# Four-layer GNN: one group's source rows fetched row by row by SyncE in the two graph passes

**Trace summary.** One profiled execution on the slowest core, in us unless ns is written; L12 is line 12 of the kernel. 1 busy time (PEld: TensorE's weight loads), 2 busy tenths in 40 slices (PEclk: granted clock), 3 DMA queues, 4 the chain that ended last, 5 costly groups with the idle time before them and its releaser, 6 DMA issues.

```text
span 3522.0 us, 52138 instructions
## 1 busy us (share of the span) xinstructions
PE 2563.5 (73%) x15364; PEld 1971.8 (56%) x15364; DVE 2068.8 (59%) x4219; ACT 1556.1 (44%) x3919; POOL 2363.2 (67%) x2449
## 2 busy tenths in 40 slices
PE   3498898864444468888678888567777785777777
PEld 3476676443444446666555565356666664666665
DVE  5265555633332257777567777447777674677777
ACT  2466665510000054444254444346666534666662
POOL 1777777067777737777667777277777727777773
PEclk9988777955555579999879999769999887898997
DMA  5533433222112122222132222176666617666661
GB/s 105 91 84 83 83 81 66 108 88 53 52 52 53 52 69 62 62 63 59 44 90 62 63 62 56 56 210 185 179 182 181 173 44 212 177 182 185 177 179 31
DMA packets 351654, 360.72 MB, mean 102 GB/s; under 512 B 125198, under 2 KB 274389, under 8 KB 351381
## 3 DMA queue, kind: packets, MB, share of 16 engines
q0 software_dynamic: 89600, 211.77, 22.8%
q1 hardware_dynamic: 255638, 143.69, 15.7%
q10 hardware_dynamic: 6148, 1.93, 0.3%
HBM read 327.08 MB, written 30.26 MB: 101 GB/s over the span
## 4 chain that ended last, share of the span: by engine, by line
POOL 40%; PE 29%; issue 16%; DVE 8%; DMA 4%; ACT 2%; SPq 1%; ACTq 1%; DVEq 0%; POOLq 0%
POOL gathered_rows L532 25%; PE QX L1366 17%; POOL gathered_rows L549 15%; PE NU L1366 7%; PE MTB L1366 3%; DMA gathered_rows<-key_value_rows,src_index 2%; DVE gathered_rows L834 1%; ACT normed_block L656 1%; DVE sums_transposed L834 1%; DVE messages L834 1%; PE MID L1366 1%; ACTq L601 1%; DMA gathered_rows<-gcn_rows 1%; DMA open_tiles<-end_ahead_penalty 0%; PE MTB L1399 0%
## 5 line engine op out<-in xcount | busy, mean ns | idle before, releaser
L532 POOL DMA_INDIRECT gathered_rows<-key_value_rows,src_index x832 | 815.6, 980 | 294.4 <-issue 251.8
L549 POOL DMA_INDIRECT gathered_rows<-gcn_rows,src_index x720 | 684.1, 950 | 301.2 <-issue 213.6
L834 DVE TENSOR_TENSOR sums_transposed<-sums_transposed,NU 128x512 f32 x624 | 425.2, 681 | 709.3 <-PE NU L1366 707.3
L1366 PE MATMUL NU<-gathered_rows 128*128 128x128 f32 x2496 | 493.2, 336 | 348.0 <-DMA gathered_rows<-relation_rows,src_relation_index 272.3
L1366 PEld LDWEIGHTS NU<-gathered_rows 128*128 128x128 f32 x2496 | 451.0, 242 | 400.0 <-issue 334.6
L532 POOL DMA_INDIRECT gathered_rows<-gat_rows,src_index x416 | 404.9, 973 | 195.0 <-issue 123.4
L549 POOL DMA_INDIRECT gathered_rows<-relation_rows,src_relation_index x416 | 398.6, 958 | 142.8 <-issue 126.5
L794 ACT ACTIVATE gathered_rows<-iota_window,dst_in_window_by_edge 128x128 f32<-128x128 f32 x832 | 264.8, 389 | 439.9 <-PE NU L1366 436.2
L1366 PE MATMUL NU<-edge_node_onehot,messages 128*128 128x128 f32 x2496 | 452.4, 311 | 9.2 <-DVE messages L834 8.7
L1366 PE MATMUL MTB<-edge_node_onehot,edge_factors 128*8 128x128 f32 (+1 forms) x2496 | 416.8, 294 | 6.1 <-DVE extra_sums_transposed L834 6.0
L1366 PEld LDWEIGHTS NU<-edge_node_onehot,messages 128*128 128x128 f32 x2496 | 407.2, 222 | 24.2 <-issue 15.7
(11 more groups left out here) (294 smaller groups left out, 4206.4 us busy)
## 6 DMA issues: line engine op xcount, KB each, us to landing
query_window<-query_rows SPq DMA_DIRECT2D x832, 66.0 KB
dst_in_window_row<-dst_in_window SPq DMA_DIRECT2D x156, 256.0 KB
gathered_rows<-key_value_rows,src_index POOLq DMA_INDIRECT x832
relation_rows<-gathered_rows SPq DMA_DIRECT2D x25, 512.0 KB, 2.6
gathered_rows<-gcn_rows,src_index POOLq DMA_INDIRECT x720, 2.5
dst_in_window_row<-src_place_and_block SPq DMA_DIRECT2D x28, 256.0 KB, 4.8
gathered_rows<-gat_rows,src_index POOLq DMA_INDIRECT x416
query_window<-gat_target_scores SPq DMA_DIRECT2D x416, 2.0 KB
```

Of the source, the lines that this page charges most:

```text
L532: pool.indirect_dma_start(out=rows_of(a, s)[:, t, :], out_offset=None, in_=a["table"], in_offset=bass.IndirectOffsetOnAxis(ap=srcI[:, TPG ...
L549: pool.indirect_dma_start(out=linear_rows(p["k"], k)[:, t, :], out_offset=None, in_=p["table"], in_offset=bass.IndirectOffsetOnAxis(ap=p[" ...
L834: return dve.tensor_tensor(o, x, y, op)
L1366: return pe.matmul(o, l, r, start=start, stop=stop)
```

**Starting point.**

| what | value |
|---|---|
| time, median of 3 | 3536.64 us (3533.01 to 3540.58) |
| profiled execution: time, span | 3523.76 us, 3522.0 us |
| PE busy | 2563.5 us (73%) |
| POOL (GpSimd) busy | 2363.2 us (67%), 2449 instructions |
| DVE busy | 2068.8 us (59%) |
| ACT busy | 1556.1 us (44%) |
| chain that ended last | POOL 40%, PE 29%, issue 16%, DVE 8%, DMA 4% |
| of it, the graph and relation gathers (line 549) | 15% |

**Computes.**

```python
x = x + gat(layernorm_relu(x))                 # layer 0: attention
x = x + relational(layernorm_relu(x))          # layer 1: rows of one of 8 relations
x = x + _L2_gnn_ref(layernorm_relu(x), ...)    # layer 2, below
x = x + transformer_convs(layernorm_relu(x))   # layer 3: two attention layers

def gcn_conv(x, src, dst, W, b, n_nodes):
    h = x @ W.T
    deg = jax.ops.segment_sum(ones, dst, num_segments=n_nodes)
    dinv = jnp.where(deg > 0, jax.lax.rsqrt(deg), 0.0)
    norm = dinv[src] * dinv[dst]
    msg = h[src] * norm[:, None]
    return jax.ops.segment_sum(msg, dst, num_segments=n_nodes) + b

h = gcn_conv(h, src, dst, W1, b1, n)           # graph pass 1
h = jax.nn.relu(graph_layernorm(h, g1, be1))
h = gcn_conv(h, src, dst, W2, b2, n)           # graph pass 2
return jax.nn.relu(graph_layernorm(h, g2, be2))
```

**Modification.** In both graph passes group 100 leaves GpSimd's list. SyncE loads the group's 512 row numbers into one partition once, waits for them, and reads them four at a time into registers. With each number it issues one DMA of one row (512 bytes) out of the table into one partition of four tiles that the graph passes don't use otherwise. It does so in batches of 40 rows, one batch after each load of positions for a picked group. In pass 1 the load of the row numbers stands ahead of the reload of the table. In pass 2 SyncE first waits until TensorE has used group 100 of pass 1. TensorE waits for four semaphores at group 100. Semaphore names that aren't used are removed.

```diff
+    SYNC_GROUP, SYNC_ROWS = 100, 40
...
+        def by_sync(p, k):
+            return p > 0 and k == SYNC_GROUP
+
+        FETCHED = [(p, k) for p in range(3) for k in range(NG) if not by_matmul(p, k) and not by_sync(p, k)]
...
+        SYNC_TILES = [Fs, Bs, Ms, M2s]
+        src_row = pe8[0:1].rearrange("p a b c -> p (a b c)").bitcast(i32)
...
+            def rows_by_number(p, r0, r1):
+
+                for r in range(r0, r1, 4):
+                    numbers = load_values(sp, src_row[:, r:r + 4], f"src_row_{p}_{r}", 4, N - 1)
+                    for i in range(4):
+                        t, e = divmod(r + i, P)
+                        sp.dma_start(SYNC_TILES[t][e:e + 1, :], gcn_d[ds(numbers[i], 1), :]).then_inc(S[f"sync_rows{t}"], 16)
+
             def picked_inputs(p, n):
 
                 tables_stored(n)
+                if p == 1:
+                    sp.dma_start(src_row, A["src"][SYNC_GROUP * SPAN:(SYNC_GROUP + 1) * SPAN].unsqueeze(0)
+                                 ).then_inc(S["src_row_loaded"], 16)
+                    sp.wait_ge(S["src_row_loaded"], 16)
+                else:
+                    sp.wait_ge(S["rows_used"], NG + SYNC_GROUP + 1)
                 sp.dma_start(table_rows, gcn_d.rearrange("(b p) d -> p b d", p=P)).then_inc(S["table_reloaded"], 16)
                 for q, (_, k) in enumerate(PICKED[PICKS * (p - 1):PICKS * p]):
...
                     sp.dma_start(drow_sb[:, done % 2, :].rearrange("p (a e) -> p a e", a=2),
                                  srow_d[:, k * SPAN:(k + 1) * SPAN].unsqueeze(0).broadcast_to([P, 2, SPAN])
                                  ).then_inc(S[f"place_in{done % 2}"], 16)
+                    rows_by_number(p, min(q * SYNC_ROWS, SPAN), min((q + 1) * SYNC_ROWS, SPAN))
...
-                    if by_matmul(p["k"], k):
+                    if by_matmul(p["k"], k) or by_sync(p["k"], k):
                         continue
...
+                    elif by_sync(p["k"], k):
+                        for t in range(TPG):
+                            pe.wait_ge(S[f"sync_rows{t}"], 16 * P * p["k"])
...
-                        last = mm(NU[k % 2][:, ds(off[t], P)], linear_rows(p["k"], k)[:, t, :], Sl[:, k % GPC, t, :],
+                        rows = SYNC_TILES[t][:] if by_sync(p["k"], k) else linear_rows(p["k"], k)[:, t, :]
+                        last = mm(NU[k % 2][:, ds(off[t], P)], rows, Sl[:, k % GPC, t, :],
                                   t == 0, t == TPG - 1)
```

More of the change, by code:

```diff
@@ L255, in gnn_stack_kernel @@
             spans_ready offsets_ready offsets_read consts_ready edges_zeroed edges_loaded dst_copied pads_stored dst_loaded x_zeroed x_loaded
-            weights_in1  lanes_ready lanesT_ready  drow_stored pen_stored pen_loaded idx_ready
+            weights_in1  lanes_ready lanesT_ready  pen_stored pen_loaded idx_ready
             wT_ready wT_used wmul_ready prep_done src_ready
@@ L259, in gnn_stack_kernel @@
             k_used ex_used ex_ready rows_used
-            drow_in0 drow_in1 st_ready expand_done prod_done qwe_kept
+            drow_in0 drow_in1 st_ready expand_done qwe_kept
             alpha_ready xT_ready scans_ready rows_ready rowscan_ready cols_ready M_ready MT_ready am_ready
@@ L264, in gnn_stack_kernel @@
             gcn_pre_psum gcn_pre_used
-            blk_copied fin_psum fin_used ext_psum  deg_psum deg_sqrt
-            gsum_psum gsum_ready gsq_ready gsqrt_done gcn_done    out_stored0  xo_ready
+            fin_psum fin_used ext_psum  deg_psum deg_sqrt
+            gsum_psum gsum_ready gsq_ready gsqrt_done    out_stored0  xo_ready
             numT_ready  hT_all deg_ready
-            src_turned src_split_ready src_rows_stored table_reloaded part1_ready rest_ready parts_ready
+            sync_rows0 sync_rows1 sync_rows2 sync_rows3 src_row_loaded src_turned src_split_ready src_rows_stored table_reloaded part1_ready rest_ready parts_ready
             place_in0 place_in1 place_ready src_onehot_ready picked_psum picked_rows""".split()
@@ L315, in by_matmul @@
             return p > 0 and k % TURN == TURN - 1
-        FETCHED = [(p, k) for p in range(3) for k in range(NG) if not by_matmul(p, k)]
+        def by_sync(p, k):
+            return p > 0 and k == SYNC_GROUP
+        FETCHED = [(p, k) for p in range(3) for k in range(NG) if not by_matmul(p, k) and not by_sync(p, k)]
         FETCH_NO = {pk: q for q, pk in enumerate(FETCHED)}
@@ L325, in pick_no @@
             return TPG * PICK_NO[p, k] + t
+        SYNC_TILES = [Fs, Bs, Ms, M2s]
+        src_row = pe8[0:1].rearrange("p a b c -> p (a b c)").bitcast(i32)
+        assert (SYNC_GROUP + 1) * SPAN <= E and SYNC_GROUP % TURN != TURN - 1
         def linear_rows(p, k):
@@ L329, in linear_rows @@
                 return picked
+            if by_sync(p, k):
+                return None
             q = FETCH_NO[p, k] % LRING
```

**Effect.** New time over old: 0.9946, so faster.

| | before | after |
|---|---|---|
| time, median | 3538.6 us (3533.0 to 3541.2, 4 executions) | 3519.3 us (3515.7 to 3521.0, 4 executions) |
| profiled execution: time, span | 3523.8 us, 3522.0 us | 3518.8 us, 3516.8 us |

The ratio is 0.9946, with a 95% interval of 0.9929 to 0.9963: the changed kernel is faster, by 19.3 us of medians where 8.6 were forecast. The two traces differ by 5.2 us only. The profiled execution of the kernel before, at 3523.8 us, was 9 to 17 us shorter than its four timed ones; that of the changed kernel, at 3518.8 us, lies among its own.

The account below looks back on a forecast made before the run. GpSimd's unpausing gathers were taken to set the end of each graph pass. From 3536.6 us, 10.0 came off for the gathers and 1.5 was added for slower ones, giving 3528 us, within 3521 to 3538.

Parts of the forecast that it names:

- 5.0 us a pass reach the end: End of each graph pass: groups 101 to 103 gathered 5.0 us earlier, group 100 found waiting; 10.0 us gained over two passes.
- SyncE has room: SyncE in the graph passes: 0.51 us a row, 20 us per 40-row batch in a 30 us period; positions still in time.
- 1 to 2 us lost to slower gathers: GpSimd's gathers: the added transfers slow them, taking 1 to 2 us off the gain; 1.5 us in the sum.
- the transfers would bring every gather to 980 ns: Rival, GpSimd's gathers: 980 ns against 950, 21 us lost against 10 won, about 3548 us; chance of slower 0.11.
- Row numbers first delay the picks by 2 us, which is hidden: Pass 1: table reload and TensorE's picks about 2 us later, hidden by TensorE's roughly 3 us waits at the end.
- the first term of the sum: Whole kernel: its time before the change, taken as 3536.6 us, from which the gain was subtracted.

**Why the prediction was right in its main mechanism and wrong in its time.**

**The main cause.** The kernel got faster because GpSimd issues eight gathers fewer, and in a graph pass it is GpSimd's last gathers for which TensorE waits at the end. GpSimd gathers without a pause, 1.25 us for each 128 rows, and four gathers are 5.0 us. Measured from the first gather to the last matmuls, the two passes took 910.0 us before, and 901.0 and 899.6 us in two executions of the changed kernel. With the group's gathers left out and nothing fetched in their place they took 899.1 us, and with a second group left out 889.6 us. That is about 5 us a group and pass, from the end of the pass or from its middle (4.2 to 5.5 for the one from the end, 4.5 and 5.0 for the one from the middle).

**"5.0 us a pass reach the end": right.** The forecast was that group 100 would be waiting for TensorE, that the gathers of the last three groups would come 5.0 us earlier, and that all of it would reach the end of the pass, 10.0 us in two passes. The traces gave 9.0 and 10.4 us. In pass 1 of the first, TensorE waited only 0.8 us for group 101, and still 3.7 and 4.0 us for the two groups behind it: GpSimd's last gathers still decided the end.

**"SyncE has room": right.** A row was put at 0.51 us from the attention layers' window loads, and took 0.56 us: a batch of 40 takes 22 us of a period of 30 us. Little room is left: SyncE also loads the positions for the groups that TensorE picks, and its waits ahead of these loads fell from 335.9 to 35.6 us in pass 1.

**"1 to 2 us lost to slower gathers": wrong, there was no such cost.** The forecast took this term off the gain without a row to work it out from. With SyncE's transfers running beside all gathers, the 720 gathers took 684.1 us, the same as without them, and the time didn't change (ratio 1.0002, 0.9989 to 1.0015). It was also feared that the transfers would bring every gather to 980 ns, the mean in the attention layers, and cost 21 us; here the mean stayed at 950 ns. What makes it 980 ns in the attention layers was not tested. The Trainium skill, "DMA: Bandwidth & Descriptors", section "SWDGE vs HWDGE vs iDMA", says that transfers issued from GpSimd and from SyncE feed different queues inside each DMA engine, which takes them in turn. The trace agrees as far as it goes: it lists GpSimd's and SyncE's transfers in two queues, q0 and q1, and the 1024 single rows left GpSimd's mean gather at 950 ns; no run here shows how a DMA engine takes the queues in turn.

**"Row numbers first delay the picks by 2 us, which is hidden": right.** The table reload is issued 1.4 us later. TensorE is through with group 99 of pass 1 at 435.6 to 436.7 us after the first gather in the three traces in which SyncE loads the row numbers and fetches the rows, and at 434.3 to 435.1 us in the four others. At most 1.3 us reached the end: pass 1 took 450.7 and 449.5 us in two traces of the changed kernel, and 449.4 us with the group's gathers left out and nothing loaded or fetched in their place.

**The time itself: wrong, in the base of the sum and in the width of the range.** The step that failed is the first term of the sum. The forecast took the median of three executions, 3536.6 us, as the kernel's time before, and from it came 3528 us, within 3521 to 3538. The profile showed already that the three executions (3533 to 3541 us) were too few: its own execution of the same kernel took 3523.8 us, 13 us less. Later, on one chip, 31 executions of the kernel before ranged from 3520.9 to 3539.2 us, with a median of 3526.9, and 7 on another chip had a median of 3531.0. The changed kernel took 3520.4 us beside the 31, ratio 0.9975 (0.9964 to 0.9987), or 8.8 us. It is the kernel before that came out otherwise (3538.6 us at first), not the changed one (3519.3 at first, 3520.4 later). So of the first measured 19.3 us (ratio 0.9946, 0.9929 to 0.9963, four executions of each) about 9 us are what the change does, and the other 10 us were not found again. That 8.8 lies so near the forecast 8.6 is luck in part: the gathers were put at 10.0 us, and the 1.5 us taken off stood for a cost that wasn't there.

The two intervals of the ratio do not even meet. An interval covers the spread of the executions in one comparison, and not what differs between two comparisons. The chip may be such a thing; no run here separates it.

**Where the spread lies.** Two traces of one and the same work, which differ in the numbers of the semaphores alone, are 13.4 us apart, and 12.0 us of it lie in the two attention passes of the last layer: 1158.6 us in one, 1170.6 us in the other. The changed kernel has been seen with 1158.8 and with 1169.4 us there. The layers ahead of the graph passes vary too: the first gather of pass 1 starts at 1287.9 to 1295.4 us in the seven traces. Renumbering the semaphores did not move the time (ratio 0.9997, 0.9981 to 1.0013). That the four timed executions of the kernel before in the first comparison had the longer attention passes, and those of the changed kernel the shorter ones, fits these numbers but isn't shown, as only profiled executions have stages. What sets the length of the attention passes in an execution stays open.

**What to carry to other kernels.**

Where one engine issues without a pause for the length of a stage and another waits for its last item, each item taken off the first is worth its full issue time, as here for one group from the middle and one from the end; check that the waiting engine still waits afterwards. By these traces TensorE's own work is the next limit here: it was through with group 99 of pass 1 at 434.3 to 436.7 us after the first gather in every trace, however many gathers were left out. With two groups left out it waited for only two gathers at the end, 1.1 and 4.7 us, and what a third would bring was not measured. Before a gain of a quarter of a per cent is forecast or believed, compare the profiled execution's own time with the timed ones: where they lie 13 us apart, as here, three or four executions did not tell 9 us from 19, and the lengths of the stages in the traces were the better measure. A transfer on an engine with time to spare costs nothing here even at 0.56 us for 512 bytes, as nothing waited for it, but one group's rows used up most of that time.

**What the runs showed of the hardware.**

In this kernel SyncE fetched data-dependent rows, with plain transfers whose addresses come from registers. The Trainium skill, "GPSIMD Engine Reference", section "Key points", calls GpSimd the only option for gathers by indirect DMA. The runs differ from it in so far as the same rows came without an indirect DMA. The price differs much: 512 rows cost SyncE about 512 x 0.56 = 287 us of issue, and cost GpSimd 5.0 us. Before the change SyncE waited for 335.9 us of pass 1 ahead of its loads of positions for the picked groups, so this price never reached the end of the pass.

The same two attention passes, with instruction counts equal to within one, took 1158.6 us in one trace and 1170.6 us in another, with GpSimd's gathers taking 408.4 us and 414.1 us in the first of them. The graph passes, which move far less data (65 GB/s against 168 to 170), took 910.0 and 910.1 us in these traces. Whether the traffic has to do with it was not tested.
